# The last batch's sixteen-state scan as a loop of its own, with its sum on TensorE

### Which function is being tuned?

```python
def step(h, inp):                       # one token; h is channels x 16 states
    x_t, dt_t, B_t, C_t = inp
    A_bar = 1.0 + A[None] * dt_t[..., None]
    B_bar = B_t[:, None, :] * dt_t[..., None]
    h = A_bar * h + B_bar * x_t[..., None]
    y_t = jnp.sum(C_t[:, None, :] * h, axis=-1)
    return (h, y_t)
...
xz = x @ W_in
xp, z = jnp.split(xz, 2, axis=-1)
x_dbl = xp @ W_xproj
dlt, Bm, Cm = jnp.split(x_dbl, [DT_RANK, DT_RANK + D_STATE], axis=-1)
delta = jnp.clip(jax.nn.softplus(dlt @ W_dt + b_dt), DT_MIN, DT_MAX)
y = _selective_scan(xp, delta, A, Bm, Cm)
y = y + D[None, None, :] * xp
y = y * jax.nn.silu(z)
return y @ W_out
...
h = _layernorm(x) * (1 + ca) + sa
x = x + ga * selective_scan_layer(h)
h = _layernorm(x) * (1 + cb) + sb
x = x + gb * (quantised(h) @ quantised(weight).T + bias)
```

### Which lines change?

The two last passes are replaced by one block, `closing()`. It first does the tail of batch 14, its four states in turn over two sets of tiles, `hb` and a part of `room`, while TensorE and ScalarE prepare batch 15. All 16 states of batch 15 then run in one loop of single tiles: GpSimd makes all B products, VectorE scans and makes all C products, and TensorE adds the products of a tile up in a PSUM bank, by an fp32 matmul with the identity (`add`); the skip term joins that sum. Sixteen tiles (`SETS` = 4 states) hold the states. The output gate of both batches moves to VectorE. The output projection of batch 14 is done inside the loop. Its layer norm, and the quantised layer of both batches, come after the loop, where all quantising steps are VectorE's (two per pair of token tiles were GpSimd's).

```diff
@@ -2304,6 +2311,596 @@
                 def _(pool):
                     pool.sem_clear(range(sems[0].num, sems[-1].num + 1))
 
+        def closing():
+            LAST = B - 1
+            SETS = 4
+            x_in = part(REST + 0, IM, T)
+            step = part(REST + 2048, IM, T)
+            drive = part(REST + 4096, IM, T)
+            state = part(REST + 6144, SETS * IM, T)
+            z_last = part(REST + 14336, IM, T)
+            rows_bc = bc_parts[:, :]
+            skips = [xd_t[:, 0, :], xd_t[:, 1, :], h_ln[:, 0, :], h_ln[:, 1, :]]
+            raw = wraw.rearrange("p a b -> p (a b)")
+            b_kept = [raw[:, i * T:(i + 1) * T] for i in range(3)]
+            low = xa[:, 1, :]
+            sets = [(hb[:, 0:4, :], hb[:, 4:8, :]), (state[:, 0:4, :], state[:, 4:8, :])]
+            Ln = namedtuple("Ln", "src dst x sq mean_at var_at at scale shift")
+            lns = [Ln(xb, h3, ln_x, ln_s, 0, 1, LAST, CA, SA),
+                   Ln(xc, h_ln, ln_x, ln_s, 4, 4, LAST - 1, CB, SB),
+                   Ln(xb, drive[:, 2:4, :], xn, drive[:, 0:2, :], 6, 7, LAST, CB, SB)]
+            Out = namedtuple("Out", "x ln rows cols banks gates bias at")
+            outs = [Out(xc, 1, xd_rows.rearrange("p a b c -> p a (b c)"), x_in[:, 0:2, :], (4, 4), acc, gbias, LAST - 1),
+                    Out(xb, 2, step[:, 0:2, :], step[:, 2:4, :], (6, 7), z_last, g3, LAST)]
+            def col(at, i):
+                return mod[1][:, i, at:at + 1]
+            def tile(n, m):
+                return state[:, (n % SETS) * IM + m, :]
+            def decay_bank(m):
+                return bank(7 - m % 2)
+            with nc.Block() as block:
+                @block.gpsimd
+                def _(pool):
+                    def tail_times(j):
+                        pool.wait_ge(tail_copied, j + 1)
+                        if j >= 2:
+                            pool.wait_ge(tail_acc, 2 * (j - 1))
+                        row = b_rows[:, j % 2, None, :].to_broadcast([P, 2, T])
+                        pool.tensor_tensor(pair_of(sets[j % 2][0], 1), pair_of(u, 1), row, ALU.mult).then_inc(tail_by_pool, 1)
+                    def tail_add(j, h):
+                        pool.wait_ge(tail_y, 2 * j + h + 1)
+                        if j >= 1:
+                            pool.wait_ge(tail_acc, 2 * (j - 1) + h + 1)
+                        pool.tensor_tensor(pair_of(acc, h), pair_of(acc, h), pair_of(sets[j % 2][0], h), ALU.add).then_inc(tail_acc, 1)
+                    def times_b(n, m):
+                        pool.wait_ge(b_copied, n + 1)
+                        if n == 0:
+                            pool.wait_ge(u_ready, m // 2 + 1)
+                            pool.wait_ge(tail_acc, 2 * TAIL)
+                        if n >= SETS:
+                            pool.wait_ge(y_summed, IM * (n - SETS) + m + 1)
+                        pool.tensor_tensor(tile(n, m), drive[:, m, :], b_kept[n % 3], ALU.mult).then_inc(b_by_pool, 1)
...
+                    for n in range(2):
+                        for m in range(IM):
+                            times_b(n, m)
+                    for n in range(2, NS):
+                        for m in range(IM):
+                            times_b(n, m)
...
+                    def row_b(n):
+                        pe.wait_ge(xd_split, 1)
+                        if n >= 1:
+                            pe.wait_ge(b_copied, n)
+                        pe.matmul(bank(4), bc_sel[:, n:n + 1].to_broadcast([P, P]), rows_bc, start=True, stop=True).then_inc(b_spread, 1)
+                    def row_c(n):
+                        if n == 0:
+                            pe.wait_ge(tail_u, TAIL)
+                            pe.wait_ge(tail_copied, TAIL)
+                        else:
+                            pe.wait_ge(y_ready, IM * n)
+                        pe.matmul(bank(5), bc_sel[:, NS + n:NS + n + 1].to_broadcast([P, P]), rows_bc, start=True, stop=True).then_inc(c_spread, 1)
+                    def add(n, m):
+                        if n == 0:
+                            pe.wait_ge(z_ready, m + 1)
+                        pe.wait_ge(y_ready, IM * n + m + 1)
+                        mm = pe.matmul(bank(m), ident[:, :], tile(n, m), start=(n == 0), stop=(n == NS - 1))
+                        mm.then_inc(y_summed, 1)
+                    def add_skip(m):
+                        pe.wait_ge(skip_ready, m + 1)
+                        pe.matmul(bank(m), ident[:, :], skips[m], start=False, stop=False)
+                    def out_proj_one(m):
+                        k = outs[0]
+                        if m == 0:
+                            pe.wait_ge(gated, 2)
+                            pe.wait_ge(b_copied, NS)
+                        else:
+                            pe.wait_ge(end_added[0], 1)
+                        for i in range(IM):
+                            mm = pe.matmul(bank(k.banks[m]), wout[:, i, m * P:(m + 1) * P], k.gates[:, i, :], start=(i == 0), stop=(i == IM - 1))
+                        mm.then_inc(end_out_done[0], 1)
+                    def out_proj_last():
+                        k = outs[1]
+                        for i in range(IM):
+                            pe.wait_ge(gated, 2 + i + 1)
+                            for m in range(DC):
+                                mm = pe.matmul(bank(k.banks[m]), wout[:, i, m * P:(m + 1) * P], k.gates[:, i, :], start=(i == 0), stop=(i == IM - 1))
+                                if i == IM - 1:
+                                    mm.then_inc(end_out_done[1], 1)
...
+                    tail_row(0, 0)
+                    mean(0)
+                    tail_row(1, 0)
+                    tail_row(0, 1)
+                    var(0)
+                    tail_row(1, 1)
+                    in_proj(0)
+                    tail_row(0, 2)
+                    in_proj(1)
+                    in_proj(2)
+                    tail_row(1, 2)
+                    in_proj(3)
+                    tail_row(0, 3)
+                    x_proj()
+                    tail_row(1, 3)
+                    for m in range(IM):
+                        dt_proj(m)
+                    row_b(0)
+                    gate_in(0)
+                    row_b(1)
+                    gate_in(1)
+                    row_c(0)
+                    gate_in(2)
+                    row_b(2)
+                    gate_in(3)
+                    for n in range(NS):
+                        add(n, 0)
+                        if 1 <= n < 3:
+                            add_skip(2 * n - 2)
+                            add_skip(2 * n - 1)
+                        add(n, 1)
+                        add(n, 2)
+                        if n + 1 < NS:
+                            row_c(n + 1)
+                        if n + 3 < NS:
+                            row_b(n + 3)
+                        add(n, 3)
+                        if n == NS - 3:
+                            out_proj_one(0)
+                        if n == NS - 2:
+                            out_proj_one(1)
+                            mean(1)
+                    var(1)
+                    out_proj_last()
+                    turn(0, 0)
+                    mean(2)
+                    turn(0, 1)
+                    var(2)
+                    back(0, 0)
+                    turn(1, 0)
+                    turn(1, 1)
+                    back(0, 1)
+                    ff(0, 0)
+                    ff(0, 1)
+                    back(1, 0)
+                    back(1, 1)
+                    ff(1, 0)
+                    ff(1, 1)
...
+                    def gate_silu(m):
+                        act.wait_ge(z_done, m + 1)
+                        act.activation(z_last[:, m, :], bank(m), ACT.Silu).then_inc(z_ready, 1)
+                    def copy_b(n):
+                        act.wait_ge(b_spread, n + 1)
+                        if n >= 3:
+                            act.wait_ge(b_by_pool, IM * (n - 2))
+                        act.activation(b_kept[n % 3], bank(4), ACT.Copy).then_inc(b_copied, 1)
+                    def decay(n, m):
+                        s = IM * n + m
+                        if s >= 2:
+                            act.wait_ge(scanned, s - 1)
+                        else:
+                            act.wait_ge(tail_y, 2 * TAIL)
+                        if n == 0:
+                            act.wait_ge(dt_ready, m // 2 + 1)
+                        act.activation(decay_bank(m), step[:, m, :], ACT.Identity, bias=1.0, scale=a_neg[:, m, n:n + 1]).then_inc(a_ready, 1)
...
+                    for m in range(IM):
+                        dt_bias(m)
+                    softplus(0)
+                    copy_b(0)
+                    softplus(1)
+                    copy_b(1)
+                    decay(0, 0)
+                    decay(0, 1)
+                    gate_silu(0)
+                    for n in range(NS):
+                        if n + 2 < NS:
```

(141 more changed lines are left out.)

216 lines of the change are left out of this document (added).

### What does the profiler show before the change?

The page is one execution under the profiler, slowest core; times in us unless marked ns, Lnnn a source line. Parts: engine busy times, 40 slices in busy tenths (PEclk is TensorE's granted clock), DMA queues, the critical chain, the costliest instruction groups (busy, mean ns, idle before and its releaser), DMA issues. The chain is left out here.

```text
span 4153.1 us, 49650 instructions
## 1 busy us (share of the span) xinstructions
PE 3452.8 (83%) x16621; PEld 2013.9 (48%) x16621; DVE 3340.8 (80%) x3678; ACT 2575.2 (62%) x3705; POOL 2758.4 (66%) x1960
## 2 busy tenths in 40 slices
PE   5487879989898989989897988989898989988522
PEld 3163544637364554637373554637364554636201
DVE  3513788989898888979897898989898898989695
ACT  2335666767666767767665666767666767766341
POOL 0031666859587776869585676859586776869564
PEclk9699999999999999999999999999999999999755
DMA  3520210203030211203030110203030110203000
GB/s 141 172 97 21 69 49 27 97 6 117 1 102 21 65 58 32 91 6 117 1 107 17 57 67 26 97 6 117 1 99 24 62 61 32 92 6 102 0 5 5
DMA packets 66250, 236.01 MB, mean 57 GB/s; under 512 B 9120, under 2 KB 9760, under 8 KB 65568
## 3 DMA queue, kind: packets, MB, share of 16 engines
q1 hardware_dynamic: 63648, 223.81, 16.0%
q10 hardware_dynamic: 2304, 8.39, 0.5%
HBM read 212.25 MB, written 19.92 MB: 56 GB/s over the span
## 5 line engine op out<-in xcount | busy, mean ns | idle before, releaser
L664 POOL TENSOR_TENSOR kept<-kept,hb 128x512 f32<-128x512 f32 x640 | 808.3, 1295 | 38.1 <-DVE hb L1981 37.6
L1972 DVE TENSOR_TENSOR_SCAN hb<-ps,hb 128x512 f32<-128x512 f32 x640 | 743.9, 1205 | 18.2 <-ACT ps L1396 13.2
L930 PE MATMUL ps<-hid_bhi,wring 128*128 128x512 f32 x1408 | 560.4, 398 | 15.9 <-DVE ln_s L1999 15.9
L1396 ACT ACTIVATE ps<-kept,a_neg 128x512 f32<-128x512 f32 x640 | 430.6, 694 | 226.8 <-DVE hb L1972 226.8
L930 PE MATMUL ps<-hid_blo,wring 128*128 128x512 f32 x1408 | 554.8, 394 | 0.0
L930 PE MATMUL ps<-hid_ahi,wring 128*128 128x512 f32 x1280 | 514.8, 402 | 4.9 <-DVE h_ln L1999 4.4
L632 POOL TENSOR_TENSOR kept<-kept,hb 128x1024 f32<-128x1024 f32 x128 | 332.0, 2604 | 274.2 <-DVE hb L1916 202.6
L625 POOL TENSOR_SCALAR_AFFINE_SELECT room<-room 128x512 f32<-128x512 f32 x256 | 224.8, 896 | 428.8 <-ACT room L1620 427.1
L930 PE MATMUL ps<-hid_alo,wring 128*128 128x512 f32 x1280 | 505.4, 395 | 0.0
L2047 DVE TENSOR_REDUCE room<-ps 128x4 f32<-128x2048 f32 (+3 forms) x256 | 375.1, 1486 | 116.9 <-PE ps L1124 116.9
L1620 ACT ACTIVATE room<-ps 128x2048 f32<-128x2048 f32 (+1 forms) x192 | 305.5, 1591 | 206.0 <-PE ps L1150 178.6
(11 more groups left out here) (215 smaller groups left out, 7338.7 us busy)
## 6 DMA issues: line engine op xcount, KB each, us to landing
wring<-w_hi SPq DMA_DIRECT2D x352, 512.0 KB, 3.3
kept<-in_wffn SPq DMA_DIRECT2D x22, 512.0 KB, 4.4
w_hi<-wring SPq DMA_DIRECT2D x22, 512.0 KB, 3.5
xn<-in_x_fm SPq DMA_DIRECT2D x17, 512.0 KB, 3.3
out_fm<-xc ACTq DMA_DIRECT2D x16, 512.0 KB, 2.7
room<-in_wmod SPq DMA_DIRECT2D x2, 1536.0 KB, 7.7
win<-in_win SPq DMA_DIRECT2D x1, 1024.0 KB, 8.8
wqk<-in_wqk SPq DMA_DIRECT2D x1, 512.0 KB, 5.8
```

What stands on the lines that cost most here:

```text
L664: pool.tensor_tensor(acc[:, m, :], acc[:, m, :], hb[:, s % 8, :], ALU.add).then_inc(acc_done, 1)
L930: mm = pe.matmul(bank(bk), w, x, start=(k == 0 and i == 0), stop=(k == K - 1 and i == 1))
L1396: act.activation(bank(2 + m % 2), dt[:, m, :], ACT.Identity, bias=1.0, scale=a_neg[:, m, n:n + 1]).then_inc(a_ready, 1)
L1972: dve.tensor_tensor_scan(hb[:, s % 8, :], bank(2 + m % 2), hb[:, s % 8, :], 0.0, ALU.mult, ALU.add).then_inc(scanned, 1)
```

### How long did it take before?

| | us |
|---|---|
| median of 3 runs | 4157.63 (4156.5 to 4163.61) |
| the profiled execution, its own time | 4154.96 |
| its span in the profile | 4153.1 |
| first record of the two last passes, from the span's start | 3838.69 |
| dt of batch 15 clipped, begins | 3892.36 |
| first single-tile scan of batch 15 (state 2) | 3956.39 |
| first matmul of the last output projection | 4098.20 |

### Did it help?

Run time went down by 1.7%.

The changed kernel takes 4087.78 us (4086.2 to 4091.35) where the kernel before takes 4157.57 us beside it: 69.8 us less, ratio 0.983, 95% interval 0.9813 to 0.9847. The forecast was 4093 us, 4077 to 4114. The span of the profiled execution is 4084.4 us.

The account below looks back on a forecast made before the run. It took VectorE to bound the middle of the last 314.4 us and to wait at both ends; opening 54, loop 129 and 67 us after it sum to 250 instead of 314 us, so 4093 us, range 4077 to 4114.

Parts of the forecast that it names:

- an opening of 54 us: Batch 14's tail beside batch 15's projections: takes the same 54 us as before, since the chain of fp32 matmuls stays.
- a loop of 129 us: Batch 15's states: 120 us of VectorE, plus 4.5 us for batch 14's operations and 4 us for the start.
- 67 us behind it: After the loop: 12 us gating, norm and turning, 33 us quantised pairs, 4 us between them, some 18 us to the end.
- 64 us less than before: From the block's start to the end: 250 us instead of 314, since heads, middle and tail had needed 206 us behind dt.
- VectorE's scans and C products, at 120 us: In the loop: 64 tiles, each a scan of 1.204 us and a C product of 0.672 us, 120 us on VectorE.
- 4.5 us for batch 14's work: In the loop: gates, residual and centring of batch 14 add 4.5 us.
- 4 us for the start: At the loop's start: 4 us added, as it stands behind silu and the gate matmuls.
- GpSimd's 82 us of products hide under VectorE: In the loop: GpSimd's 64 products of 1.278 us are 82 us and hide.
- The slower outcome that the forecast named: GpSimd's 82 us of products hold VectorE up for their whole length, more in the longer end: 4175 us; slower 0.03.
- TensorE might bind the loop at its lower clock: In the loop: four fp32 matmuls a state, 7.7 to 8 us beside VectorE's 7.5, costing at most 8 us.
- gating and norm: After the loop: gating, layer norm and turning take 12 us.
- four quantised pairs: After the loop: on VectorE alone about 8.2 us each, 33 us, with 4 us of adds and norms between.

### Why was the prediction right, and where its steps missed?

The forecast was 4093 us (4077 to 4114), built as an opening of 54 us, a loop of 129 us and 67 us behind it, 64 us less than before. The kernel takes 4087.78 us instead of 4157.57; from the first matmul of the block to the end it takes 243.2 us instead of 314.1.

**The main cause.** Two things in about equal parts, both shown by runs that put one or both back. First, the order of the work: the last batch's 16 states run in one loop of single tiles, where before its first two states (the head) and its last four (the tail) worked on pairs of tiles in turn. With the old division of work between the engines in this new order, the block takes 280.3 us, 33.8 less than before. VectorE was idle for 78.7 of the 260.7 us behind dt before; in that run it is idle for 39.1 of the 224.8 us from its first product in the loop on, while its work stays about the same (182.0 and 185.7 us). Some 7 us of this are batch 14's quantising, which stood exposed between the states of the head (taking 10.5 us of it out there gave 10.3 us) and now lies mostly under batch 15's layer norm (taking 10 us out there gave 3.1 us); that is an estimate from the two runs. The rest was not taken apart further by a run; the traces put most of it ahead of the last output, where VectorE's idle time fell from 41.5 to 14.0 us: before, 38.8 us of it lay in the head and the tail, and a state of the tail took 13.5 us against 8.97 in the middle. Behind, it fell from 37.2 to 25.2 us. That the output gates, the products dt times x and GpSimd's quantising steps moved to VectorE is part of the same 33.8 us, and its share was not tested. Second, the division of work: with three of a state's four B products (the products with the row of B, all GpSimd's in the changed kernel) back on VectorE the block is 29.9 us longer, and with the sum on GpSimd too another 7.1 us.

**The loop is VectorE's scans and C products, at 120 us, with 4.5 us for batch 14's work and 4 us for the start: right in kind, with terms off that cancel.** A state takes 6.85 us, not 7.5, since mean durations overlap: 109.6 us for 16. On top come 13.3 us inside the loop: 5.9 for batch 14's gates, residual and centring, 6.5 of waiting for its output projection, and 0.9 of two short waits near the start. The 6.5 us are the term that the forecast left out. VectorE's residual stands in its queue behind a scan that ends just before the projection starts, so the scans behind it wait until the projection is done (4.01 us; its first half takes 3.60 us). The second half, which uses the same PSUM bank and comes a state later, makes VectorE wait again (2.49 us). With the 8.0 us from the clipping of dt to the first scan the forecast's 129 us are 131, close by luck: the states are 10.4 us shorter, batch 14's work with its waits and the start 12.8 us longer.

**GpSimd's 82 us of products hide under VectorE: right.** They take 82.3 us, and the scans 1.210 us where they took 1.204. The slower outcome that the forecast named, GpSimd holding VectorE up, did not come. These scans and C products read one operand from PSUM. Where both inputs lie in SBUF it does come, in the opening of the changed kernel (groups by form):

```profile
L2764 DVE TENSOR_TENSOR_SCAN hb<-hb 128x1024 f32<-128x1024 f32 x4 | 14.0, 3512 | 0.2
L2359 POOL TENSOR_TENSOR kept<-kept,room 128x1024 f32<-128x1024 f32 x4 | 13.8, 3461 | 3.5 <-DVE room L2771 3.5
...
L2784 DVE TENSOR_TENSOR room<-room 128x1024 f32<-128x1024 f32 x2 | 5.4, 2716 | 0.1
```

Such a scan takes 2.28 us, and such a GpSimd addition 2.35 us, when the other engine is idle (in the kernel before, at 3906.61 and 3890.54 us); side by side their means are 3.4 to 3.5 us each. The Trainium skill, page "SBUF — State Buffer", section "Who interferes with whom", says that a VectorE instruction contends with GpSimd when both its inputs are in SBUF and GpSimd reads SBUF, and that one with at most one input there, outside the modes that use two ports, does not; both halves agree with this trace, by the 3.5 and 1.210 us above.

**The opening takes what it took, 54 us up to the clipping of dt: 48.6 us.** Before it was 53.4 us. The forecast took it that the chain of matmuls sets this time; now VectorE's tail of batch 14 does, as VectorE is busy for 45.3 of the 48.8 us (before 40.3 of 53.8) and clips without a wait, where it had waited for 2.59 us. The 4.8 us are given back before the first scan, which comes 56.6 us behind the block's start: the products dt times x are VectorE's now, both inputs lie in SBUF (2.72 us each), and the first scan stands behind both in VectorE's queue. The forecast had no term for them beside its 4 us for the loop's start; they and the two clips are 8.0 us.

**TensorE might bind the loop at its lower clock and cost up to 8 us: it did not.** VectorE's C products wait 0.2 us for it in the whole loop. In an undisturbed 76 us of the loop TensorE is busy for 53.11 us and the granted clock is 1.00, the upper level. With the old division of the work, the sum on GpSimd, TensorE works 8.35 of 60 us and the clock is 0.50; before the change it was 0.51 in the middle states. The Trainium skill, page "TensorE: Matmul & The Clock Gate", Part 1, section "What's actually happening", says that a monitor sets how many of the clock's pulses pass, by how busy the array has been; the trace agrees. So the sum pays a little for itself: the projection that shares the loop runs at the upper level (its first half 3.60 us instead of 6.53), and VectorE's two waits for it are 6.5 us together instead of 10.9 us.

**What the forecast did not separate.** It took moving the B products and moving the sum as one thing. They depend on each other: with all B products on GpSimd and the sum there too, GpSimd binds at 9.78 us a state and the block takes 276.8 us, only 3.5 less than with the old division. With the sum on TensorE and three of four B products on VectorE it takes 273.2 us. Both together give 243.2 us. The whole came out within 7 us of the forecast's 250 us partly by luck, since its misses lie on both sides.

**Behind the loop 67 us: 63.7 us**, with gating and norm at 10.6 us (12 forecast), four quantised pairs and what stands between them at 37 us (37), and 16 us to the end (18). A pair on VectorE alone takes 8.06 us (8.2 forecast), where it took 8.82 with two steps on GpSimd. The two stretches of the kernel before that the forecast read, 17.5 us of quantising and 14.0 us behind it, overlap by the last step of 1.05 us; a double count of 1 us at most.

### What carries over to other kernels?

In a loop bound by one engine, take the distance between two turns of the pattern from the timeline, not the sum of mean durations (here 6.85 us against 7.5), and look for instructions in its queue that wait for another engine's long result: two of them cost 6.5 us here. An engine that is freed is worth only what it then takes over from the binding one: the sum on TensorE left the states at 8.65 us until the B products followed. And a software pipeline's first and last turns deserve a code of their own when the binding engine idles in them (78.7 of 260.7 us here). Here the number of buffers did not carry it: four tiles did as well as sixteen.

### What did the runs show of the hardware?

- Four tiles are enough: C product, matmul with the identity and next B product of a tile fit under VectorE's work on the three others, and the block takes 242.1 us with four tiles and 243.2 with sixteen.
- GpSimd's additions and products of 128x512 in float32 show 1.27 to 1.32 us a record, but follow each other every 1.22 us where GpSimd binds (9.78 us for eight).
- The unchanged part ahead of the block ended between 3838.98 and 3844.56 us, by program. No run asked why; on this kernel a difference of less than 6 us between such programs is better read from the stretch that was changed.
